# Layer two of an attention and feed-forward kernel: value bias written by ScalarE, residual rows added by accumulating transfers, the fifth product by inner products

## What was changed

The bias of the values, `bv * rr`, is now the first thing in each quarter of the output tile: ScalarE writes it (`begin`), and the rows of `x` are added onto it by transfers on GpSimd's software queue with `accum_op=ALU.add` (`add_x`); GpSimd then adds `b2` as before. VectorE's `bias` passes and SyncE's loads of `x` in layer two are gone. P5 is done by inner products like the other four, with its own mixed weights, a fifth set of GpSimd sums in layer one, four more VectorE sums per block, and takes that add each bank to two row halves (`take_both`). The weights of P3 are loaded in the last part of layer one; of P5's weights two parts (the plain ones and the last mixed one) come earlier still, and the rest behind P7's. The scratch tiles of the operand sums alternate over five products in place of four.

```diff
-TWO = ("P6", "P7", "P3", "P4")
+TWO = ("P6", "P7", "P5", "P3", "P4")
...
+    opn = {k: [t[:, m * 2048:(m + 1) * 2048] for m in range(3)] for k, t in opn.items()}
+    opn["P5"] = [r2[:, 0:512].bitcast(FP8), r2[:, 512:1024].bitcast(FP8), r3[:, 2048:2560].bitcast(FP8)]
...
 
-    QUARTERS = ((0, 0), (0, 1), (1, 1), (1, 0))
...
 
+    made = [(b, k) for b in range(NG) for k in ("P6", "P7", "P5", "P3", "P4")]
+
+    def made_in(b, k):
+        return scr[made.index((b, k)) % 2]
+
+    def made_before(b, k):
+        m = made.index((b, k)) - 2
+        return made[m] if m >= 0 else None
...
             else:
                 m = stored[k]
                 sp.dma_start(opq[k], wb_h.ap()[m * 128:(m + 1) * 128, 0:8192]).then_inc(d_op[k], 16)
...
+                if k == "P5":
+                    sp.dma_start(opn[k][2], wb_h.ap()[m * 128:(m + 1) * 128, 12288:14336]).then_inc(d_op[k], 16)
+                else:
+                    for n in range(3):
+                        sp.dma_start(opn[k][n], wb_h.ap()[m * 128:(m + 1) * 128, 8192 + n * 2048:10240 + n * 2048]
+                                     ).then_inc(d_op[k], 16)
+            if k != "P5":
+                load_opv(k)
+
+        def load_opv(k):
             m = int(k[1]) - 1
             sp.dma_start(opv[k], wvb_h.ap()[m * 128:(m + 1) * 128, :]).then_inc(d_op[k], 16)
+
+        def load_rest():
+            m = stored["P5"]
+            sp.wait_ge(v_c, 2 * NR)
+            for n in range(2):
+                sp.dma_start(opn["P5"][n], wb_h.ap()[m * 128:(m + 1) * 128, 8192 + n * 2048:10240 + n * 2048]
+                             ).then_inc(d_op["P5"], 16)
+            load_opv("P5")
...
                 if (i, v) == (13, 0):
-                    sp.wait_ge(d_wb, 16 * 9)
+                    sp.wait_ge(d_wb, 16 * 10)
                     sp.wait_ge(d_wvb, 16 * 7)
-                    for k in ("P1", "P2", "P6"):
+                    for k in ("P1", "P2", "P6", "P5"):
                         load_op(k)
+                if (i, v) == (15, 0):
+                    for c in range(3):
+                        sp.wait_ge(d_hs[c], 16 * 20)
+                    load_op("P3")
                 if (i, v) == (14, 3):
 
                     sp.wait_ge(d_xvs[0], 16 * NG)
...
         sp.wait_ge(pe_f, 7 * NR)
-        load_xo(0, 0, 0)
-        sp.dma_start(b2b, b2_h.ap().to_broadcast([128, D])).then_inc(d_bb, 16)
-        sp.dma_start(bvb, bv_h.ap().to_broadcast([128, D])).then_inc(d_bb, 16)
+        sp.dma_start(bvb, bv_h.ap().to_broadcast([128, D])).then_inc(d_bb[0], 16)
+        sp.dma_start(b2b, b2_h.ap().to_broadcast([128, D])).then_inc(d_bb[1], 16)
         load_op("P7")
-        load_xo(0, 0, 1)
-        load_op("P5")
-        load_xo(0, 1, 1)
-        load_xo(0, 1, 0)
-        for c in range(3):
-            sp.wait_ge(d_hs[c], 16 * 20)
-        load_op("P3")
+        load_rest()
         load_op("P4")
         for b in range(NG):
             for (i, j), R, which in (((0, 0), rnd(b, "X"), "C"), ((1, 1), rnd(b, "P5"), "C"),
                                      ((0, 1), rnd(b, "P3"), "B"), ((1, 0), rnd(b, "P4"), "B")):
                 sp.wait_ge(v_o, taken(R, which))
                 sp.dma_start(x_quarter(out_h, b, i, j), xoq(i, j)).then_inc(d_oq[2 * i + j], 16)
-                if b + 1 < NG:
-                    sp.wait_ge(d_oq[2 * i + j], 16 * (b + 1))
-                    load_xo(b + 1, i, j)
...
-            elif i < 10:
+            elif i < 11:
                 inner_sums(i - 6)
-                if i == 9:
+                if i == 10:
                     load_wv()
...
+        def add_x(b, i, j):
+            n = 2 * i + j
+            gp.wait_ge(a_x, 4 * b + QUARTERS.index((i, j)) + 1)
+            gp.dma_start(xoq(i, j), x_quarter(x_h, b, i, j), accum_op=ALU.add).then_inc(d_xq[n], 16)
...
-            gp.wait_ge(v_b, 4 * b + QUARTERS.index((i, j)) + 1)
+            gp.wait_ge(p_b, 4 * b + QUARTERS.index((i, j)) + 1)
...
+        add_x(0, 0, 0)
+        gp.wait_ge(d_bb[1], 16)
         add_b2(0, 0, 0)
+        add_x(0, 1, 1)
         for b in range(NG):
+            add_x(b, 0, 1)
+            add_b2(b, 1, 1)
+            add_x(b, 1, 0)
             add_b2(b, 0, 1)
-            add_b2(b, 1, 1)
+            add_b2(b, 1, 0)
             add_run(b, rnd(b, "P6"), 0, 1)
-            add_b2(b, 1, 0)
+            if b + 1 < NG:
+                add_x(b + 1, 0, 0)
             add_run(b, rnd(b, "P7"), 1, 1)
             add_run(b, rnd(b, "P7"), 1, 0)
             if b + 1 < NG:
                 add_b2(b + 1, 0, 0)
+                add_x(b + 1, 1, 1)
...
-            if k in ("P3", "P4"):
-                v.wait_ge(pe_o, stepped[rnd(b, "P6" if k == "P3" else "P7"), "3"])
-            elif b > 0:
-                v.wait_ge(pe_o, stepped[rnd(b - 1, "P3" if k == "P6" else "P4"), "3"])
+            p = made_before(b, k)
+            if p is not None:
+                v.wait_ge(pe_o, stepped[rnd(*p), "3"])
...
+            elif k == "P5":
+                done(b, "S1")
...
-        def bias(b, i, j):
-            n = 4 * b + QUARTERS.index((i, j))
-            v.wait_ge(p_b, n + 1)
-            for r in range(2):
-                q = 4 * order2[b] + 2 * i + r
-                t = xo[:, i, r, j * 512:(j + 1) * 512]
-                k = v.scalar_tensor_tensor(t, bvb[:, j * 512:(j + 1) * 512], rr[:, q:q + 1], t, ALU.mult, ALU.add)
-                if r == 0:
-                    own.mark(k)
-                else:
-                    k.then_inc(v_b, 1)
...
+            v.wait_ge(pe_o, stepped[R, which])
             v.wait_ge(v_o, took[R, which] - 1)
-            if name == "X":
-                v.wait_ge(v_b, 4 * b + 1)
-                own.settle()
-                t = xo[:, 0, r, 0:512]
-                v.tensor_tensor(t, t, bank(obank(R, which)), ALU.add).then_inc(v_o, 1)
+            v.wait_ge(p_b, 4 * b + 1)
+            own.settle()
+            t = xo[:, 0, r, 0:512]
+            v.tensor_tensor(t, t, bank(obank(R, which)), ALU.add).then_inc(v_o, 1)
+
+        def take_both(b, which):
+
+            R = rnd(b, "P5")
+            v.wait_ge(pe_o, stepped[R, {"A": "2", "E": "5", "D": "4", "CB": "v"}[which]])
+            v.wait_ge(v_o, took[R, which] - 1)
+            if which == "A":
+                v.wait_ge(p_u, 3 * b + 2)
+            if which in "AD":
+                x = bank(obank(R, which), 256).unsqueeze(1).to_broadcast([128, 2, 256])
+                t = xo[:, :, "AD".index(which), 512:768]
+            elif which == "E":
+                x = bank(obank(R, "E"), 256).unsqueeze(1).unsqueeze(1).to_broadcast([128, 2, 2, 256])
+                t = xo[:, :, :, 768:1024]
             else:
-                v.wait_ge(p_u, 3 * b + 2)
-                t = xo[:, :, r, 512:1024]
-                v.tensor_tensor(t, t, bank(obank(R, which)).unsqueeze(1).to_broadcast([128, 2, 512]), ALU.add).then_inc(v_o, 1)
+                x = ps8[:, obank(R, "C"):obank(R, "B") + 1, 0:256].unsqueeze(1).to_broadcast([128, 2, 2, 256])
+                t = xo[:, :, :, 768:1024]
+            v.tensor_tensor(t, t, x, ALU.add).then_inc(v_o, 1)
...
             sum2(b)
             inner_all(b, "P6")
             sum1(b)
-            if b == 0:
-                v.wait_ge(d_bb, 32)
-                bias(b, 0, 0)
             inner_all(b, "P7")
-            take_whole(b, "X", "A")
-            take_whole(b, "X", "C")
+            take_whole(b, "A")
+            take_whole(b, "C")
             sum4(b)
-            bias(b, 0, 1)
-            take(b, "P6", "A")
-            take(b, "P6", "E")
-            take(b, "P6", "D")
-            take(b, "P6", "CB")
+            for which in ("A", "E", "D", "CB"):
+                take(b, "P6", which)
+            inner_all(b, "P5")
+            for which in ("A", "E", "D", "CB"):
+                take(b, "P7", which)
             inner_all(b, "P3")
-            bias(b, 1, 1)
-            take(b, "P7", "A")
-            take(b, "P7", "E")
-            take(b, "P7", "D")
-            take(b, "P7", "CB")
+            for which in ("A", "E", "D", "CB"):
+                take_both(b, which)
             inner_all(b, "P4")
-            bias(b, 1, 0)
-            take_whole(b, "P5", "A")
-            take_whole(b, "P5", "C")
-            take(b, "P3", "A")
-            take(b, "P3", "E")
-            take(b, "P3", "D")
-            take(b, "P3", "CB")
+            for which in ("A", "E", "D", "CB"):
+                take(b, "P3", which)
             if b + 1 < NG:
                 sum3(b + 1)
-                bias(b + 1, 0, 0)
             take(b, "P4", "A")
...
+        def begin(b, i, j):
+
+            if b == NG:
+                return
+            if b > 0:
+                a.wait_ge(d_oq[2 * i + j], 16 * b)
+            for r in range(2):
+                q = 4 * order2[b] + 2 * i + r
+                k = a.activation(xo[:, i, r, j * 512:(j + 1) * 512], bvb[:, j * 512:(j + 1) * 512], AF.Copy,
+                                 scale=rr[:, q:q + 1])
```

(121 more changed lines are left out.)

## What the kernel has to compute

```python
B, S, D_IN, D_OUT = (4, 2048, 1024, 1024)   # Wq, Wk, Wv: 1024 x 1024; x: 16 x 4096 x 1024, float32
def attn(X):
    Q = X @ Wq + bq; K = X @ Wk + bk; V = X @ Wv + bv
    S_ = jnp.tril(jnp.einsum('bqd,bkd->bqk', Q, K)) / sqrt(1024)
    A = jax.nn.softmax(S_, axis=2)
    return jnp.einsum('bqk,bql->bql', A, V)  # each row of V times the sum of its row of A
def ffn(x):                                  # W1: 4096 x 1024, W2: 1024 x 4096, both made ternary
    h = jax.nn.gelu(jnp.einsum('bsd,fd->bsf', x, ternary(W1)) + b1, approximate=False)
    return jnp.einsum('bsf,df->bsd', h, ternary(W2)) + b2
xn = layernorm(x)
out = x + attn(xn) + ffn(xn)
```

## Baseline

| | before |
|---|---|
| median of 3 runs | 2470.27 us |
| lowest of the 3 | 2469.83 us |
| the profiled execution, its own time | 2470.06 us |
| its span, slowest core | 2468.5 us |
| spans of the 8 cores | 2456.6 to 2468.5 us |
| PE busy | 2436.3 us (99%) |
| DVE busy | 1811.2 us (73%) |
| ACT busy | 952.9 us (39%) |
| POOL busy | 853.3 us (35%) |
| DMA | 440.22 MB, mean 178 GB/s |

### One profiled run, no edit

The page is one execution under the profiler, slowest core; times in us unless marked ns, Lnnn a source line. Parts: engine busy times, 40 slices in busy tenths (PEclk is TensorE's granted clock), DMA queues, the critical chain, the costliest instruction groups (busy, mean ns, idle before and its releaser), DMA issues.

```text
span 2468.5 us, 49722 instructions; the slowest of 8 cores (2456.6 to 2468.5 us)
## 1 busy us (share of the span) xinstructions
PE 2436.3 (99%) x17248; PEld 1668.0 (68%) x17248; DVE 1811.2 (73%) x2457; ACT 952.9 (39%) x2261; POOL 853.3 (35%) x769
## 2 busy tenths in 40 slices
PE   7999999999999999999999999899999999999999
PEld 3544444444444888888888888666667766667766
DVE  4766887788687576776777655787888888787776
ACT  4666665444444555555555555001001010001000
POOL 1011120001120465445553110545554455555444
PEclk9999999999999999999999999999999999999999
DMA  9688986656443576888997761955444454455552
GB/s 282 191 225 223 256 221 177 171 156 158 119 121 122 142 169 163 201 222 203 212 248 183 192 201 50 303 161 170 161 154 154 163 178 161 160 169 175 165 176 75
DMA packets 200052, 440.22 MB, mean 178 GB/s; under 512 B 54352, under 2 KB 67168, under 8 KB 187008
## 3 DMA queue, kind: packets, MB, share of 16 engines
q1 hardware_dynamic: 134752, 270.73, 39.3%
q0 software_dynamic: 23584, 85.56, 12.4%
q10 hardware_dynamic: 41472, 80.75, 10.2%
HBM read 282.29 MB, written 146.31 MB: 174 GB/s over the span
## 4 chain that ended last, share of the span: by engine, by line
PE 96%; DMA 2%; DVE 1%; issue 1%; ACT 0%; POOL 0%; ACTq 0%; SPq 0%; DVEq 0%; POOLq 0%
PE ps L1621 30%; PE ps L1514 18%; PE ps L1760 15%; PE ps L1669 13%; PE ps L1501 9%; PE ps L1764 4%; PE ps L1676 3%; PE ps L1611 2%; PE ps L1520 1%; DMA w2s<-wkt 1%; DMA xnt<-xv 1%; PE ps L1478 0%; DMA w1s<-bv_r 0%; POOL w1s L843 0%; ACTq L1315 0%
## 5 line engine op out<-in xcount | busy, mean ns | idle before, releaser
L1621 PE MATMUL ps<-xnt,w1s 128*128 128x256 bf16 (+1 forms) x3840 | 478.2, 273 | 0.6 <-DVE ps L1059 0.5
L1514 PE MATMUL ps<-xnt,r 128*128 128x512 bf16 (+3 forms) x2304 | 460.9, 361 | 0.0
L1405 ACT ACTIVATE r<-ps,b1l 128x256 f16<-128x256 f32 x896 | 350.4, 480 | 203.0 <-DVE ps L1063 203.0
L1059 DVE COPY ps<-ps 128x512 f32<-128x512 f32 x360 | 250.4, 698 | 242.6 <-PE ps L1621 241.2
L1621 PEld LDWEIGHTS ps<-xnt,w1s 128*128 128x128 fp8e4 x3840 | 375.0, 98 | 46.0 <-issue 2.2
L843 POOL TENSOR_TENSOR w1s<-w1s 128x256 f32<-128x256 f32 x256 | 277.6, 1116 | 319.2 <-DMA w1s<-x 232.0
L1514 PEld LDWEIGHTS ps<-xnt,r 128*128 128x128 bf16 x2304 | 219.7, 98 | 234.1
L1621 PE MATMUL ps<-xnt,w2s 128*128 128x256 f16 (+1 forms) x2880 | 373.2, 273 | 0.5 <-DVE ps L1059 0.5
L1669 PE MATMUL ps<-r,xnt 128*128 128x512 fp8e4 x1536 | 348.7, 380 | 5.4 <-DMA xnt<-xv 5.4
L1424 ACT ACTIVATE ps<-ps 128x256 f32<-128x256 f32 x192 | 70.8, 369 | 659.8 <-PE ps L1760 408.0
L1621 PEld LDWEIGHTS ps<-xnt,w2s 128*128 128x128 fp8e4 x2880 | 281.7, 98 | 33.6 <-issue 1.0
(11 more groups left out here) (146 smaller groups left out, 2952.5 us busy)
## 6 DMA issues: line engine op xcount, KB each, us to landing
hs<-r SPq DMA_DIRECT2D x60, 1024.0 KB, 10.7
xnt<-hs ACTq DMA_DIRECT2D x60, 1024.0 KB, 6.0
w1s<-x SPq DMA_DIRECT2D x64, 512.0 KB, 4.5
out<-w1s SPq DMA_DIRECT2D x64, 512.0 KB, 4.1
r<-x SPq DMA_DIRECT2D x61, 512.0 KB, 8.5
w2s<-w1t POOLq DMA_DIRECT2D x32, 512.0 KB, 8.4
xs<-xnt SPq DMA_DIRECT2D x16, 1024.0 KB, 6.3
w2s<-w2t POOLq DMA_DIRECT2D x32, 512.0 KB, 6.0
```

Source lines behind the costliest of these rows:

```text
L1059: v.tensor_copy(bank(fbank(R, dst)), bank(fbank(R, src))).then_inc(v_k, 1)
L1405: a.activation(h_place(i, t, g, h), w, AF.Gelu, bias=b1l[:, t + 16 * g:t + 16 * g + 1]).then_inc(a_g, 1)
L1514: m = t.matmul(b, qt[:, o:o + 128], xnt[:, c * 4096 + j * 512:c * 4096 + j * 512 + w], start=j == 0, stop=j == NJ - 1)
L1621: k = t.matmul(bank(fbank(R, which))[:, q * 256:(q + 1) * 256], w[:, j, f * 128:(f + 1) * 128], x[:, j, :], start=fresh and q == 0 and j = ...
```

## A guess before measuring

Layer two was taken to be bound by TensorE's matmul columns. From 2470 us, minus 14 for P5, minus 6.8 for the gap, plus 2 for block 0 gave 2451 us, range 2444 to 2463.

## Measured

The edit cost 0.69% of the run time.

| | before | after |
|---|---|---|
| median | 2470.05 us (4 runs) | 2488.43 us (4 runs) |
| ratio, 95% interval | | 1.0069, 1.0057 to 1.0081 |
| profiled execution, its own time | 2470.06 us | 2485.39 us |
| its span, slowest core | 2468.5 us | 2483.8 us |
| PE / DVE busy | 2436.3 / 1811.2 us | 2430.6 / 1795.4 us |

The medians are over all runs; in a few of these the cores of one die showed a lower granted clock and took up to 18% longer, so the ratios are taken without them and are the safer figure wherever two kernels are compared.

A forecast was written before the change was run, and what follows sets the result against it.

The forecast's parts named there:

- The fifth block product (P5) by inner products gives 14 us: Layer two: 72 matmuls of 256 columns replace two strips, 0.8 to 0.9 us less for each of 16 blocks.
- A gap of 5.35 us at the start of block 1: TensorE's wait for the next block's operands before 1597.87 us, expected gone with earlier weight loads: minus 6.8 us.
- Block 0 loses 2 us to the later residual quarter: First residual quarter, now after bias row, ScalarE pass and software-queue transfer, may hold block 0's first take: plus 2 us.
- These adds have several us of slack: GpSimd's bias and running-sum adds in every block have several us to spare, so a stall gets a few per cent.
- VectorE stays below TensorE: Layer two: VectorE loses eight passes of 0.92 us a block, gains four sums and two takes, stays less busy than TensorE.
- ScalarE has room: Layer two: ScalarE can take its added work; no size given.
- The other side: Late accumulating transfers delay GpSimd's adds and VectorE's takes, stalling 4 us a block: 2520 us, a few per cent.

The follow-up runs named there:

- the reordered kernel: Changed kernel with GpSimd's and ScalarE's order altered in block 0 and VectorE's first take ahead of P7's sums in every block: 2459.63 us, ratio 0.9947.

## Afterwards

### Why the prediction was wrong

The prediction was 2451 us with a range to 2463; measured were 2488.43 us. The main cause: the new path of the residual rows makes in-order engines wait, or puts their work where another engine had no time to spare. Put into the kernel before by itself, that path took 2508.4 us, 1.3% more than before (interval 0.6 to 2.1%), and layer two went from 924.6 to 952.9 us on the median core. With the same work in another order of issue the changed kernel took 2459.6 us, 0.53% less than before (interval 0.36 to 0.69%).

Of the 37 us by which the forecast was short, about 15 lie in block 0 (the first 512 rows of layer two) and about 15 in the 15 later blocks, at the median core; 5 more come from the slowest core, whose layer two was 8.1 us longer than the median in place of 3.0.

- **The fifth block product (P5) by inner products gives 14 us: right in mechanism, a little too large.** The forecast's own figures, 8.64 less 7.83 us, make 0.81 us a block and 13.0 in all, not 14. A block without a wait took 57.34 us before and 56.57 after: 0.77 us, or 12.4 over 16 blocks. With either the `b2` passes or the accumulating transfers left out of the 15 later blocks, these took 852.3 us in both kernels against 863.9 before.
- **A gap of 5.35 us at the start of block 1, and slower matmuls behind it, go with the earlier loads, 6.8 us: right that the gap goes, wrong in size, and which part of the change did it is not shown.** No wait of TensorE for a transfer is left in layer two. None was left either with the residual path alone and the loads where they had been, but there block 0 was so much longer that they had time to land. In the reordered kernel block 0 took 57.0 us, less than before, and still no transfer was waited for. But 5.35 us was one core's; the waits for transfers in layer two were 0 to 5.6 us over the eight cores, 2.6 at the median.
- **Block 0 loses 2 us to the later residual quarter: the mechanism was half seen, the size wrong. This is the step that failed in block 0.** Block 0 went from 60.6 us to 69.8 at the median core. I followed only the first quarter of the output tile to VectorE's first take (its first adding of a finished bank); there TensorE waited 2.61 us on the slowest core. I did not follow GpSimd's program down its queue, where the fourth transfer, the last `b2` pass and the add of the running sum `run` stand behind waits for landings. That was 13.7 us on this core and 6 to 15 on the eight. Issuing all four transfers first and adding `run` earlier took block 0 to 63.5 us. ScalarE's copy of P5's first bank then stood behind a wait for a store that took about 17.7 us to land; writing the next block's bias later, and taking the first bank earlier, brought block 0 to 57.0. TensorE's granted clock was 0.66 on average from 1580 to 1600 us, after the stop, and its first eight matmuls took 1.86 us in place of 1.03 or 1.04.
- **"These adds have several us of slack": the step that failed in the later blocks.** I judged GpSimd's adds against their own deadlines, and there was room. I did not ask what they do to the engine beside them. VectorE's chain of operand sums up to the first take of a block took 15.2 us. In the changed kernel TensorE waited for that take 63 times in the later blocks, and the chain less the wait was 15.5 to 15.9 us each time: there was room for about 15.8, or 0.6 us of slack. Where GpSimd issued a transfer and ran its `b2` passes right behind it, single sums of VectorE's lost 2.6 to 3.6 us, 69 of them in 120 chains; where either was left out, none did. The chain grew to 16 to 18 us in about half of the blocks and 19.9 at worst, and the 15 blocks took 865.5 us where 851.8 were to be had. Cutting the `b2` passes there brought the chain to 11.9 us, leaving out the transfers to 14.7, and moving the take ahead of four sums left waits of 0 to 3.4 us a core.
- **"VectorE stays below TensorE" and "ScalarE has room": true of busy time and of no use.** VectorE's busy time went down by 16 us and it became the engine that TensorE waits for; ScalarE is 42% busy and held TensorE up by waiting.
- **The other side was named and under-weighed.** I gave late adds a few per cent, as a stall of 4 us in every block. They came as one wait of 6 to 15 us in block 0. The later blocks lost about 1 us each, 4 us only now and then, and by longer sums on VectorE rather than by late adds.

What stays open: why, of 90 sums of VectorE's that began within 0.5 us of passes of GpSimd's right behind an issue, 69 were held up for the length of four passes and 21 were not. This is read from the traces; no run put a pause between issue and passes. Of 177 sums where there was such a pause none was held up so, and none with either the transfers or the passes left out.

### What to carry to other kernels

Before a transfer or a pass is moved to an engine with room, write down that engine's program in order with what each item waits for: a wait for a landing holds back everything behind it, and here cost 14 us in one block on an engine that was 37% busy. Look for the slack of each chain that frees a bank, not for busy shares: here it was 0.6 us on an engine that was 0.8 busy. Price a block from two neighbouring blocks without waits in the trace: here that gave 0.77 us where single starts of matmuls gave 0.81 and the forecast took 0.87. When such a change loses, try the order first; the same work with a few items moved went from 0.7% slower to 0.5% faster.

### What the runs showed of the hardware

VectorE's 16-bit sum of 128x4096 takes 2.28 or 2.29 us alone. Beside GpSimd's passes most took 2.3 to 2.9 us, and three on core 5 of the changed kernel took 5.00, 5.08 and 5.63. In these three GpSimd's passes began 0.04 or 0.08 us before the sum or 0.28 us after it, and ran on, a new one every 0.7 us, while the sum lost about the length of four. The offset alone does not decide it: on the same core sums took 2.29 us where the passes began 0.30 or 0.35 us after them. In the long cases the passes followed an issue of a transfer without a pause; in these two GpSimd had waited 0.37 and 0.51 us between the issue and the passes.

The Trainium skill, in "SBUF — State Buffer", section "SBUF: two separate sides", says that the port pair of the two engines is an exclusive lock held for a whole instruction. The trace agrees where one instruction is lost: a sum that began 0.21 us into a pass of 0.72 us took 2.66 us, and a pass that began 0.26 us into a sum took 2.60 in place of 0.71. It differs in the long waits, which lasted over four instructions of GpSimd, not one.

An accumulating transfer of 512 KB costs GpSimd 1.19 us to issue and lands in 6.0 us at the median (slowest core of the changed kernel); the plain load of the same rows from SyncE landed in 4.5 before. The Trainium skill, in "DMA: Bandwidth & Descriptors", section "SWDGE vs HWDGE vs iDMA", has accumulation only on GpSimd's software queue, so the issue time comes with the operation; no run here tried another queue.
